# Routed 8-head attention in one straight pipeline over 16 batches, with 64-row score tiles and the shares applied on GpSimd

## The chip, the cores and the metric

One core of one Trainium2 chip runs the whole kernel. The metric is device time in microseconds (us). PE is TensorE, DVE is VectorE, ACT is ScalarE, POOL is GpSimd; PEld is the weight load of PE. SBUF is the working memory; PE writes its products into PSUM, which has eight banks of 128 x 512 fp32.

## What is computed

A small transformer of four pairs of layers, each adding tanh(gate) times a layer of the normalised input to x, for 16 batches of 128 tokens of 128 values. Its layers, in the order of the kernel's stages, are L0A, L0F, L1A, L1F, L2A, L2F, L3A, L3F. The change concerns L2F, attention with a routing of heads:

```python
s = sigmoid(x @ Ws)                     # 8 heads
vals, idx = top_k(s, 3)
scores = zeros_like(s).at[..., idx].set(vals)
q = (x @ Wq) by heads; k, v = halves of (x @ Wkv) by heads   # 8 heads of 64
attn = softmax((q * 64 ** -0.5) @ k.T)
out = attn @ v
proj = out @ Wo + bo                    # per head
return sum over heads of proj * scores
```

## The kernel before

The program is written engine by engine: each engine has its list of instructions, in order, and waits on semaphores for the others. There is no planner; the order of the work is the order in which the lists are written. `x_all` holds x in SBUF throughout. Every stage handles NG = 4 groups of GB = 4 batches.

In L2F (lines 1353 to 1595) the four groups are a loop, with the last turn written out. A group goes like this. PE turns the normalised x (L304) and ACT copies it to `xnT` (L310). PE forms the routing logits (L1504), four projections for q, four for k (L1496) and four for v (L1498), each of 512 columns. ACT evicts q, each bank in two halves of 64 rows (L1386), into a `t_q` of eight slots: every head has its own 128-row slot, whose other 64 rows were zeroed once by POOL (L1891), so that the score product over 128 rows adds nothing from the other head. ACT also evicts half of v (L1388), DVE evicts k and the other half of v (L1432). DVE turns the logits into shares: sigmoid, and a rank of the eight heads by comparing all pairs (L1437 to L1441 and `rank_dve`, L344 to L354).

Then come the heads in eight steps, m = 0 to 7: batch m // 2, and of its eight heads the even ones or the odd ones. PE forms four score products (L1515), DVE their row maxima (L1460), ACT the exponentials with their sums (L1410). DVE takes the reciprocal of the sums, multiplies it by the routing shares and multiplies the weights by the result (L1453 to L1455). PE turns the weights (L1524), ACT copies them to SBUF (L1405), PE forms the weighted values (L1534: four products that all write the same 64-column half). DVE copies a finished batch to SBUF (L1488), PE projects it out with a bias row from the shares (L1544, L1546). After four batches DVE adds the group to x in one instruction (L316). Statistics and normalisation of the next group (L252 to L260, rstd on POOL at L290) stand inside the group.

Before the first group of L2F, PE and DVE also merge the low-rank weights for L3A (L1621 to L1640). L3A itself is written out over its 16 batches, one round per batch, in which each engine works on a different batch.

Of the kernel before, what the change touches and what calls it, by code (L numbers as in the profile page):

```python
# [126 lines left out]
def build(nc, x_in, ctx_in, ctxT_in, cell_in, seq_in, imask_in, imaskT_in, pack_in, out, layers=LAYERS):  # L127
    with ExitStack() as stack:
# [1159 lines left out]
        def l2a_pe(pe):  # L1288
# [56 lines left out]
            with pe.Fori(0, NG - 1) as i:  # L1345
# [7 lines left out]
        areas[0] = AHEAD2  # L1353
        t_q = work(2 * C2, T)
        areas[0] = 0
        t_k = work(C2, T)
        t_v = work(GB * H8, DH64)
        t_sig, t_sel, t_sc = work(GB, H8), work(GB, H8), work(GB, H8)
        t_wide = work(2, GB, 64).rearrange("p k b (e j) -> p k b e j", e=8)
        t_scT = work(GB, S, p=H8)  # L1360
        t_nmax, t_sum, t_r = work(2, 4), work(2, 4), work(2, 4)
        t_p, t_pT = work(2, C2, S), work(2, C2, S)
        t_oT = work(2, C2, S)
        l2f_zeroed, l2f_gate_psum, l2f_e, l2f_sc, l2f_psum, l2f_by_act, l2f_by_dve, l2f_s_psum, l2f_max, l2f_scT_psum, l2f_scT, \
            l2f_exp, l2f_p, l2f_pT_psum, l2f_pT, l2f_oT_psum, l2f_oT = (
                sem(f"l2f_{n}") for n in "zeroed gate_psum e sc psum by_act by_dve s_psum max scT_psum scT "
                "exp p pT_psum pT oT_psum oT".split())
        NH = 2 * GB

        def l2f_out(n):  # L1370

            if n < 2 * C2:
                return t_k[:, n // 2, :]
            return t_v[:, (n - 2 * C2) * H8:(n - 2 * C2 + 1) * H8, :]

        def l2f_in(n):
            a = bank[1 + n % 4][:, :]
            return a if n < 2 * C2 else a.rearrange("p (h d) -> p h d", d=DH64)

        def l2f_act(act, ended):  # L1380
            def projected(i, n):
                act.wait_ge(l2f_psum, i * 12 + n + 1)
                if n < 2 * C2:
                    for half in range(2):
                        rows = slice(DH64 * half, DH64 * (half + 1))
                        last = act.activation(t_q[rows, n + half, :], l2f_in(n)[rows], ACT.Copy, scale=DH64 ** -0.5)  # L1386
                else:
                    last = act.activation(l2f_out(n), l2f_in(n), ACT.Copy)  # L1388
                last.then_inc(l2f_by_act, 1)

            def ahead(i):
                turned_act(act, L2F, i)
                act.wait_ge(l2f_gate_psum, i + 1)
                act.activation(t_sig, bank[0][:, 0:GB * H8].rearrange("p (b h) -> p b h", b=GB), ACT.Exp, scale=-1.0)\
                   .then_inc(l2f_e, 1)
                projected(i, 0)
                projected(i, 2)

            def turn(i, last_turn):
                for n in range(4, 2 * C2, 2):  # L1400
                    projected(i, n)

                def turned_p(m):
                    act.wait_ge(l2f_pT_psum, i * NH + m + 1)
                    act.activation(t_pT[:, m % 2, :, :], by4(1 + m % 2), ACT.Copy).then_inc(l2f_pT, 1)  # L1405

                for m in range(NH):
                    act.wait_ge(l2f_max, i * NH + m + 1)
                    for c in range(C2):
                        last = act.activation(t_p[:, m % 2, c, :], by4(6 + m % 2)[:, c, :], ACT.Exp,  # L1410
                                              bias=t_nmax[:, m % 2, c:c + 1], accum_out=t_sum[:, m % 2, c:c + 1])
                    last.then_inc(l2f_exp, 1)
                    if m < 2:
                        projected(i, 2 * C2 + 2 * m)
                    if m:
                        turned_p(m - 1)
                turned_p(NH - 1)
                if not last_turn:
                    ahead(i + 1)

            act.wait_ge(l2f_zeroed, 1)
            ahead(0)
            with act.Fori(0, NG - 1) as i:
                turn(i, False)
            turn(NG - 1, True)

        def l2f_dve(dve, ended):
            weights(dve, 5)

            def projected(i, n):  # L1430
                dve.wait_ge(l2f_psum, i * 12 + n + 1)
                dve.tensor_copy(l2f_out(n), l2f_in(n)).then_inc(l2f_by_dve, 1)  # L1432

            def ahead(i):

                dve.wait_ge(l2f_e, i + 1)
                ended(dve.tensor_scalar(t_sig, t_sig, 1.0, None, ALU.add))  # L1437
                ended(dve.reciprocal(t_sig, t_sig))
                rank_dve(dve, ended, t_sig, t_sel, (t_wide[:, 0], t_wide[:, 1]), TOP2,
                         (lambda: projected(i, 1), lambda: projected(i, 3), nothing))  # L1440
                dve.tensor_tensor(t_sc, t_sig, t_sel, ALU.mult).then_inc(l2f_sc, 1)  # L1441

            def body(i, stats, apply):
                last = isinstance(i, int)
                for n in range(5, 2 * C2, 2):
                    projected(i, n)
                stats()

                def normed(m):

                    b, half = divmod(m, 2)
                    dve.wait_ge(l2f_exp, i * NH + m + 1)
                    ended(dve.reciprocal(t_r[:, m % 2, :], t_sum[:, m % 2, :]))  # L1453
                    ended(dve.tensor_tensor(t_r[:, m % 2, :], t_r[:, m % 2, :], t_sc[:, b, half::2], ALU.mult))
                    dve.tensor_tensor(t_p[:, m % 2, :, :], t_p[:, m % 2, :, :], bc(t_r[:, m % 2, :], C2, -S), ALU.mult)\  # L1455
                       .then_inc(l2f_p, 1)

                for m in range(NH):
                    dve.wait_ge(l2f_s_psum, i * NH + m + 1)
                    dve.tensor_reduce(t_nmax[:, m % 2, :], by4(6 + m % 2), AX_X, ALU.max, negate=True)\  # L1460
                       .then_inc(l2f_max, 1)
                    if m == 1:
                        projected(i, 2 * C2 + 1)
                        projected(i, 2 * C2 + 3)
                        dve.wait_ge(l2f_scT_psum, i + 1)
                        dve.tensor_copy(t_scT, by4(0)[0:H8]).then_inc(l2f_scT, 1)
                        dve.wait_ge(l2f_sc, i + 1)
                    if m:
                        normed(m - 1)
                    if m > 1 and m % 2 == 1:  # L1470
                        l2f_out_dve(dve, i, m // 2 - 1)
                    if m == 6:
                        apply()
                normed(NH - 1)
                l2f_out_dve(dve, i, GB - 1)
                if not last:
                    ahead(i + 1)
                update_dve(dve, L2F, i, 5)

            l3a_merge_dve(dve, ended)  # L1480
            ahead(0)
            ended.straight_over()
            over_groups_dve(dve, ended, L2F, 27, body)

        def l2f_out_dve(dve, i, b):

            dve.wait_ge(l2f_oT_psum, i * GB + b + 1)
            dve.tensor_copy(t_oT[:, b % 2, :, :], by4(3 + b % 2)).then_inc(l2f_oT, 1)  # L1488

        def l2f_pe(pe):  # L1490
            def projection(i, n):
                if n >= 4:
                    pe.wait_ge((l2f_by_act, l2f_by_dve)[n % 2], i * 6 + (n - 4) // 2 + 1)
                if n < 2 * C2:
                    w = W(("l2_Wq", "l2_Wk")[n % 2], n // 2 * 128, 128)
                    last = pe.matmul(bank[1 + n % 4][:, :], w, xnT[:, :, :], start=True, stop=True)  # L1496
                else:
                    last = pe.matmul(bank[1 + n % 4][:, :], xnT[:, n - 2 * C2, :], W("l2_Wv"), start=True, stop=True)  # L1498
                last.then_inc(l2f_psum, 1)

            def ahead(i):
                pe.wait_ge(xnT_ready, turned(L2F) + i + 1)
                for b in range(GB):
                    last = pe.matmul(bank[0][:, b * H8:(b + 1) * H8], xnT[:, b, :], W("l2_Ws"), start=True, stop=True)  # L1504
                last.then_inc(l2f_gate_psum, 1)
                projection(i, 0)
                projection(i, 1)

            def turn(i, last_turn):
                def scores(m):  # L1510
                    b, half = divmod(m, 2)
                    if m >= 2:
                        pe.wait_ge(l2f_exp, i * NH + m - 1)
                    for c in range(C2):
# [4 lines left out]
                def turn_p(m):  # L1519
                    pe.wait_ge(l2f_p, i * NH + m + 1)  # L1520
                    if m >= 2:
                        pe.wait_ge(l2f_pT, i * NH + m - 1)
# [620 lines left out]
```

## Time and profile before

| | |
|---|---|
| median of 3 runs | 948.44 us (945.69 to 948.49) |
| profiled execution | 946.12 us |
| span of its instructions | 944.3 us, mean granted clock of PE 0.796 |
| PE, PEld, DVE, ACT, POOL busy | 665.4, 437.7, 543.1, 330.7, 126.7 us |

The profiled execution is one run with the hardware profiler; its span goes from its first to its last instruction. Lines as L1515 are those of the kernel. "Idle before" is the time an engine stood before an instruction, with the instruction that released it. The granted clock is a share of 2.4 GHz. A matmul's end is modelled, so the distance between starts says more of PE than its busy time. In a table of stretches the busy times stand in the order PE, PEld, DVE, ACT, POOL, each with its count of instructions, and behind them the granted clock.

### The profile page before, as it was taken

To read this page: it belongs to the slowest core of one execution; us is meant where nothing else is said; L and a number is where in the kernel's file an instruction comes from. 1 tells how busy PE (TensorE), PEld (TensorE's weight loads), DVE (VectorE), ACT (ScalarE), POOL (GpSimd) and SP (SyncE) were. 2 spreads that over 40 slices of the span, in tenths; PEclk is the share of its full clock that TensorE was granted. 3 is DMA by queue.
4 is the path that set the end of the run, shared out by engine and by line. 5 is a ranking of instruction groups with operands and counts; after the bars stand their busy time and mean duration, and the time that the engine had idled before them with its cause. 6 is when DMAs were issued, how large, how long until landed. Compare 5 with 4: busy or idle time off the path is not lost.

```text
span 944.3 us, 11729 instructions
## 1 busy us (share of the span) xinstructions
PE 665.4 (70%) x3999; PEld 437.7 (46%) x3999; DVE 543.1 (58%) x1245; ACT 330.7 (35%) x731; POOL 126.7 (13%) x125
## 2 busy tenths in 40 slices
PE   2654900645507777867889868988989789897797
PEld 1443400612203334326778736675857456564454
DVE  2575698399995666433445577565664344545233
ACT  2221675500003433433222226454554344442211
POOL 1110600055402122024001000002000000000000
PEclk9775955767767888775555569999999899999889
DMA  9200000000000000000000000000000000000001
GB/s 375 87 0 1 0 0 0 0 1 1 0 0 0 0 0 0 1 0 1 0 0 0 1 0 1 1 0 0 0 1 1 1 1 2 1 2 1 1 1 45
DMA packets 2197, 12.45 MB, mean 13 GB/s; under 512 B 240, under 2 KB 624, under 8 KB 1008
## 3 DMA queue, kind: packets, MB, share of 16 engines
q1 hardware_dynamic: 2160, 11.96, 3.1%
q8 instruction: 23, 0.38, 0.2%
q14 instruction: 14, 0.11, 0.0%
HBM read 10.91 MB, written 1.05 MB: 13 GB/s over the span
## 4 chain that ended last, share of the span: by engine, by line
issue 68%; DVE 11%; PE 9%; POOL 7%; ACT 2%; DMA 1%; POOLq 0%; DVEq 0%; SPq 0%; ACTq 0%
POOL area L780 3%; PE bank L701 2%; PE bank L713 2%; DVE xn L260 1%; POOL area L915 1%; DMA area<-in_seq 1%; PE bank L304 1%; DVE area L671 1%; DVE area L662 1%; DVE f_amax L672 1%; DVE f_amax L663 1%; DVE area L974 1%; PE bank L500 1%; DVE area L572 1%; DVE x_all L316 1%
## 5 line engine op out<-in xcount | busy, mean ns | idle before, releaser
L290 POOL TENSOR_TENSOR rstd<-var,minus_half 128x4 f32<-128x4 f32 x28 | 30.2, 1077 | 592.1 <-DVE var L243 592.1
L1701 DVE TENSOR_REDUCE area<-bank 128x8 f32<-128x1024 f32 x32 | 38.9, 1221 | 73.9 <-PE bank L1778 73.9
L829 PE MATMUL bank<-area,pack 128*128 128x512 f32 x64 | 37.1, 746 | 36.4 <-POOL area L780 25.2
L304 PE MATMUL bank<-pack,xn 128*128 128x128 f32 x96 | 20.5, 351 | 56.7 <-DVE xn L260 22.7
L713 PE MATMUL bank<-area 128*128 128x128 f32 x96 | 14.7, 328 | 55.3 <-DVE area L679 55.3
L260 DVE TENSOR_SCALAR xn<-x_all,mean,rstd 128x128 f32 (+1 forms) x112 | 48.4, 519 | 4.7 <-POOL rstd L290 4.6
L310 ACT ACTIVATE area<-bank 128x512 f32<-128x512 f32 (+1 forms) x12 | 7.2, 596 | 123.3 <-PE bank L304 123.3
L1410 ACT ACTIVATE area<-bank,area 128x128 f32<-128x128 f32 x128 | 45.2, 372 | 12.5 <-DVE area L1460 11.4
L304 PEld LDWEIGHTS bank<-pack,xn 128*128 128x128 f32 x96 | 14.0, 179 | 67.0 <-issue 35.9
L1682 ACT ACTIVATE area<-bank 128x1024 f32<-128x1024 f32 x32 | 31.0, 1021 | 32.9 <-PE bank L1788 32.9
L829 PEld LDWEIGHTS bank<-area,pack 128*128 128x128 f32 x64 | 15.2, 245 | 57.7 <-DVE area L798 34.4
L713 PEld LDWEIGHTS bank<-area 128*128 128x128 f32 x96 | 14.3, 242 | 56.3 <-DVE area L679 56.3
L1025 PE MATMUL bank<-pack,area 128*128 128x512 f32 x64 | 37.9, 677 | 0.0
L1534 PE MATMUL bank<-area 128*64 128x128 f32 x256 | 34.8, 279 | 4.2 <-ACT area L1405 4.2
L1515 PE MATMUL bank<-area 128*128 128x128 f32 x256 | 33.8, 278 | 4.4 <-DVE area L1432 4.4
L1768 PE MATMUL bank<-c_mask,identb 128*128 128x512 bf16 x128 | 35.2, 400 | 1.9 <-ACT area L1666 1.9
L868 ACT ACTIVATE area<-bank 128x512 f32<-128x512 f32 x32 | 19.1, 597 | 45.3 <-PE bank L1025 26.7
L915 POOL TENSOR_TENSOR area<-area 128x512 f32<-128x512 f32 x16 | 20.7, 1292 | 104.4 <-DVE area L974 97.6
L974 DVE TENSOR_TENSOR area<-area 128x512 f32<-128x512 f32 x32 | 21.3, 690 | 23.1 <-POOL area L915 12.8
L1515 PEld LDWEIGHTS bank<-area 128*128 128x128 f32 x256 | 30.8, 192 | 8.0 <-ACT area L1386 7.6
L780 POOL TENSOR_TENSOR area<-ctx,k_rot 128x512 f32 (+1 forms) x32 | 33.8, 1091 | 0.0
L1323 PE MATMUL bank<-xnT,area 32*128 32x128 f32 x128 | 33.1, 436 | 0.0
(326 smaller groups left out, 1623.4 us busy)
## 6 DMA issues: line engine op xcount, KB each, us to landing
pack<-in_pack SPq DMA_DIRECT2D x1, 1607.0 KB, 19.9
pack<-in_pack SPq DMA_DIRECT2D x1, 1276.5 KB, 16.3
pack<-in_pack SPq DMA_DIRECT2D x1, 1092.0 KB, 18.2
x_all<-in_x SPq DMA_DIRECT2D x1, 1024.0 KB, 4.8
area<-in_cell SPq DMA_DIRECT2D x1, 1024.0 KB, 7.2
area<-in_seq SPq DMA_DIRECT2D x1, 1024.0 KB, 9.2
ctxT<-in_ctxT SPq DMA_DIRECT2D x1, 1024.0 KB, 11.0
ctx<-in_ctx SPq DMA_DIRECT2D x1, 1024.0 KB, 13.1
```

The source lines that it names most:

```text
L260: last = dve.tensor_scalar(xn[:, b, :], group(x_all, i, b, 1), mean[:, b:b + 1], rstd[:, b:b + 1], ALU.subtract, ALU.mult)
L304: last = pe.transpose(by4(0)[:, b, :], src[:, b, :], W("ident"))
L713: last = pe.matmul(by4(1 + k)[:, b, :], q[:, c, b * 128:b * 128 + 128], f_wT[:, 6 + c, :], start=(c == 0), stop=(c == C0 - 1))
L780: pool.tensor_tensor(r_kv[:, n, :].rearrange("p (h e d) -> p h e d", h=8, e=DH8), l1a_half(v, n, True), l1a_half(k, n, False), ALU.mult).t ...
L829: pe.matmul(bank[n][:, :], W("causalT"), r_kv[:, n, :], start=True, stop=True)\
L1025: pe.matmul(bank[4 + m % 2][:, :], e_x1[:, b, :], W("l1_expertT", half * 512, 512), start=False, stop=True)\
L1323: mm = pe.matmul(by4(6 + h % 2)[:, b, :], m_kT[rows, b, :], xnT[rows, b, :], start=True, stop=True)
L1410: last = act.activation(t_p[:, m % 2, c, :], by4(6 + m % 2)[:, c, :], ACT.Exp, bias=t_nmax[:, m % 2, c:c + 1], accum_out=t_sum[:, m % 2, c ...
L1515: last = pe.matmul(by4(6 + m % 2)[:, c, :], t_q[:, 2 * c + half, b * S:(b + 1) * S], t_k[:, c, b * S:(b + 1) * S], start=True, stop=True)
L1534: last = pe.matmul(by4(3 + b % 2)[DH64 * half:DH64 * (half + 1), c, :], t_v[:, b * H8 + 2 * c + half, :], t_pT[:, m % 2, c, :], start=True ...
L1701: dve.tensor_reduce(most[:, 2 * half:2 * half + 2, :], two(2 * half).rearrange("p r (s k) -> p r s k", s=4), AX_X, ALU.max, negate=True).t ...
L1768: pe.matmul(by4(k + r), identb[:, :], c_mask[:, which, :].unsqueeze(1).to_broadcast([128, 4, S]), start=True, stop=False)
```

## The change

L2F becomes one straight pipeline over 16 batches, in rounds, as L3A is. In round b, PE forms the scores of batch b + 1, turns and weighs batch b - 1, and projects out batch b - 2; three of the next group's twelve projections go between these. In detail:

- `t_q` has four slots in place of eight and no zeroed rows. Scores multiply 64 rows; even heads (rows 0 to 63) and odd heads (rows 64 to 127) alternate and go to two banks. The weighted values alternate between the two 64-column halves.
- The product of weights and shares moves from DVE to POOL, per half batch. The copy of the turned weights moves from ACT to DVE.
- q is evicted in one instruction; DVE takes five evictions per group (k and one v), ACT seven.
- The rank takes fewer steps. x is updated batch by batch, 128 columns each.
- `t_k`, `t_v`, `t_q`, `t_p` and others have two buffers each. x of the first group is turned after the last update of L2A.
- The merge for L3A goes in two parts to rounds 1 and 5; POOL's memsets for L3A go between share products.

The core of the diff, the new lists of PE, DVE and POOL, and the merge:

```diff
-                    for c in range(C2):
-                        last = pe.matmul(by4(6 + m % 2)[:, c, :], t_q[:, 2 * c + half, b * S:(b + 1) * S],
-                                         t_k[:, c, b * S:(b + 1) * S], start=True, stop=True)
+            def scores(b):
...
+                for c in range(C2):
                     for half in range(2):
                         rows = slice(DH64 * half, DH64 * (half + 1))
+                        last = pe.matmul(by4(2 * (b % 2) + half)[:, c, :], t_q[i % 2][rows, c, n * S:(n + 1) * S],
+                                         t_k[i % 2][rows, c, n * S:(n + 1) * S], start=True, stop=True)
+                last.then_inc(l2f_s_psum, 1)
...
+                for c in range(C2):
+                    for half in range(2):
+                        last = pe.matmul(by4(6)[DH64 * half:DH64 * (half + 1), c, :], t_v[i % 2][:, n * H8 + 2 * c + half, :],
+                                         t_pT[:, half, c, :], start=True, stop=True)
+                last.then_inc(l2f_oT_psum, 1)
...
+            for b in range(B + 2):
+                i, n = divmod(b, GB)
+                slots = l2f_slots(b)
+                if b + 1 < B:
+                    scores(b + 1)
+                if slots:
...
+                    project(*slots[0], SLOT[0])
+                if 1 <= b <= B:
...
+                    turn_p(b - 1, 0)
+                if slots:
...
+                    if b >= 2:
+                        pe.wait_ge(l2f_oT, b - 1)
+                    project(*slots[1], SLOT[1])
+                if 1 <= b <= B:
...
+                    turn_p(b - 1, 1)
+                if slots:
+                    l2f_moved(pe, *slots[0])
+                    project(*slots[2], SLOT[2])
+                if b >= 2:
+                    if b <= B:
+                        pe.wait_ge(l2f_pT, 2 * (b - 1) + 1)
...
+                    out(b - 2)
+                if 1 <= b <= B:
...
+                    weighted(b - 1)
...
+                if n == 0 and i < NG:
+                    turn_scores(i, 5)
+                if b in (1, 5):
+                    l3a_merge_pe(pe, b // GB)
+                if n == 2 and i + 1 < NG:
+                    gates(i + 1, 5)
+                if n == 3 and i + 2 < NG:
+                    turn_x(i + 2, 5)
```

On DVE, where `move` is an eviction of a projection, `shares` the reciprocal and the product with the routing shares, `turned_p` the copy of turned weights, and `route` the rank (compare, compare equal, mask, add, sum, and one instruction that compares and multiplies):

```diff
+                if b + 1 < B:
+                    maxima(b + 1, 0)
+                    maxima(b + 1, 1)
...
+                if 1 <= b <= B:
+                    turned_p(b - 1, 0)
...
+                if b < B:
+                    shares(b, 0)
+                if 1 <= b <= B:
+                    turned_p(b - 1, 1)
...
+                    if n == 1:
...
+                        norm_stats_dve(dve, ended, *then)
+                    if n == 2:
+                        norm_apply_dve(dve, *then)
+                if n == 3 and i + 1 < NG:
+                    route(i + 1)
+                if b >= 2:
+                    update(b - 2)
+                if b < B:
+                    shares(b, 1)
+                if 1 <= b <= B:
+                    out(b - 1)
...
+                if b in (1, 5):
+                    l3a_merge_dve(dve, ended, b // GB)
```

On POOL:

```diff
-            pool.memset(t_q[:, :, :], 0.0).then_inc(l2f_zeroed, 1)
...
+            def shared_out(b, half):
+                pool.wait_ge(l2f_r, 2 * b + half + 1)
+                p = t_p[b % 2][:, half, :, :]
+                pool.tensor_tensor(p, p, bc(t_r[b % 2][:, half, :], C2, -S), ALU.mult).then_inc(l2f_p, 1)
```

## Rows read from the trace of the kernel before

**Rows 1.** Table of stretches in L2F: us, then busy us and instructions by engine, clock.

```profile
551.88:565.88 14.00, 13.12 (x30) 7.23 (x31) 9.48 (x29) 4.93 (x9) 0.00 (x0) 0.72 0.00 1
565.88:608.97 43.09, 38.96 (x240) 28.28 (x241) 26.68 (x69) 22.65 (x84) 1.01 (x1) 1.00 0.00 1
...
695.10:729.24 34.14, 30.21 (x212) 23.93 (x211) 20.33 (x52) 17.23 (x74) 1.01 (x1) 1.00 0.00 1
```

**Rows 2.** Waits in the first full group: total us, times, longest us.

```profile
ACT area L1405 <- PE bank L1524: 10.0, 8, 3.5
...
PEld bank L1515 <- ACT area L1386: 3.8, 2, 2.1
```

**Rows 3.** Order in time in L2F, PE: start us, us, engine, line, instruction.

```profile
574.74 0.66 PE L1524 MATMUL bank<-pack,area 128*128 128x128 f32 x4 [0.89 <-DVE area L1455]
575.24 1.06 PE L1515 MATMUL bank<-area 128*128 128x128 f32 x8
576.22 1.09 PE L1534 MATMUL bank<-area 128*64 128x128 f32 x8
```

**Rows 4.** Order in time in a round of L3A, PE.

```profile
770.85 1.08 PE L1797 MATMUL bank<-area 128*32 128x128 f32 x32
771.86 1.04 PE L1768 MATMUL bank<-c_mask,identb 128*128 128x512 bf16 x4
772.83 1.15 PE L1788 MATMUL bank<-area 32*128 32x256 f32 x16
```

**Rows 5.** Order in time around the start of L2F, PE and DVE.

```profile
543.78 1.09 PE L304 MATMUL bank<-pack,xn 128*128 128x128 f32 x4
...
553.75 0.41 DVE L1635 TENSOR_TENSOR c_left<-c_left,c_mid 1x256 f32<-1x256 f32 x1
...
556.07 4.24 PE L1496 MATMUL bank<-xnT,pack 128*128 128x512 f32 x5
...
559.62 5.41 PE L1496 MATMUL bank<-xnT,pack 128*128 128x512 f32 x12
```

**Rows 6.** Instructions by line, DVE and ACT, and order in time on DVE.

```profile
L1488 DVE COPY area<-bank 128x512 f32<-128x512 f32 x4 | 2.8, 692 | 7.4 <-PE bank L1534 7.4
...
L344 DVE TENSOR_TENSOR area<-area 128x256 f32<-128x256 f32 x1 | 0.4, 426 | 0.0
...
L1410 ACT ACTIVATE area<-bank,area 128x128 f32<-128x128 f32 x32 | 11.3, 372 | 2.9 <-DVE area L1460 2.6
...
L1717 DVE SCALAR_TENSOR_TENSOR x_all<-bank,tg,x_all 128x128 f32<-128x128 f32 x16 | 5.5, 344 | 2.6 <-PE bank L1811 2.6
...
565.68 0.86 DVE L252 BATCH_NORM_STATS2 stats<-x_all 128x6 f32 x4
...
567.31 1.35 DVE L1460 TENSOR_REDUCE area<-bank 128x4 f32<-128x512 f32 x2
...
573.61 0.15 DVE L1453 RECIPROCAL area<-area 128x4 f32<-128x4 f32 x1
...
573.99 0.69 DVE L1455 TENSOR_TENSOR area<-area 128x512 f32<-128x512 f32 x1
```

**Rows 7.** Instructions by line on POOL, whole span: busy us, mean ns, idle before.

```profile
L915 POOL TENSOR_TENSOR area<-area 128x512 f32<-128x512 f32 x16 | 20.7, 1292 | 104.4 <-DVE area L974 97.6 <-PE bank L1035 6.8
...
L1883 POOL TENSOR_SCALAR pack<-pack 128x512 f32<-128x512 f32 x2 | 4.1, 2033 | 0.2
```

**Rows 8.** Order in time: normalisation beside POOL in L1F, and alone in L2F.

```profile
305.70 2.11 DVE L260 TENSOR_SCALAR xn<-x_all,mean,rstd 128x128 f32 x4
...
305.96 1.26 POOL L915 TENSOR_TENSOR area<-area 128x512 f32<-128x512 f32 x1 [1.50 <-DVE area L974]
...
587.15 1.11 DVE L260 TENSOR_SCALAR xn<-x_all,mean,rstd 128x128 f32 x4
```

**Rows 9.** Table of stretches: inside L2A and inside L3A.

```profile
466.00:495.00 29.00, 25.41 (x112) 21.74 (x112) 14.58 (x47) 8.71 (x27) 1.01 (x1) 0.50 0.00 0
760.00:860.00 100.00, 88.58 (x1114) 56.29 (x1113) 45.97 (x101) 43.11 (x64) 3.02 (x3) 0.97 0.01 2
```

More of the change, by code:

```diff
@@ L1348, in l2a_pe @@
             heads(NG - 1, True)
-        areas[0] = AHEAD2
-        t_q = work(2 * C2, T)
         areas[0] = 0
[L1356 to L1363, printed above, removed]
@@ new lines, in build @@
+        assert areas[0] <= AHEAD3
+        areas[0] = AHEAD3 + 4736
+        t_q = [work(C2, T) for _ in range(2)]
+        t_p = [work(2, C2, S) for _ in range(2)]
+        t_pT = work(2, C2, S)
+        t_oT = [work(C2, S) for _ in range(2)]
+        t_scT = [work(GB, S, p=H8) for _ in range(2)]
+        t_gt, t_ge = (work(GB, 64).rearrange("p b (e j) -> p b e j", e=8) for _ in range(2))
+        t_xT = [xnT[:, :, :], work(GB, S)]
+        l2f_gate_psum, l2f_e, l2f_sc, l2f_psum, l2f_by_act, l2f_by_dve, l2f_s_psum, l2f_max, l2f_scT_psum, l2f_scT, \
+            l2f_exp, l2f_r, l2f_p, l2f_pT_psum, l2f_pT, l2f_oT_psum, l2f_oT, l2f_y, l2f_updated = (
+                sem(f"l2f_{n}") for n in "gate_psum e sc psum by_act by_dve s_psum max scT_psum scT "
+                "exp r p pT_psum pT oT_psum oT y updated".split())
@@ L1399, in turn @@
[L1399 to L1408, printed above, removed]
-                    for c in range(C2):
[L1410 to L1483, printed above, removed]
@@ new lines, in out @@
+            def out(b):
+                i, n = divmod(b, GB)
+                if n == 0:
+                    pe.wait_ge(l2f_scT, i + 1)
+                pe.matmul(bank[4][:, 0:S], t_scT[i % 2][:, n, :], W("l2_bo"), start=True, stop=False)
+                pe.wait_ge(l2f_oT, b + 1)
+                for c in range(C2):
+                    last = pe.matmul(bank[4][:, 0:S], t_oT[b % 2][:, c, :], W("l2_Wo", c * 128, 128),
+                                     start=False, stop=(c == C2 - 1))
+                last.then_inc(l2f_y if n < GB - 1 else y_ready, 1)
@@ new lines, in updated @@
+            def updated(b):
+                i, n = divmod(b, GB)
+                if n < GB - 1:
+                    pe.wait_ge(l2f_updated, i * (GB - 1) + n + 1)
+                else:
+                    pe.wait_ge(x_updated, X0 + 4 * L2F + i + 1)
+            weights(pe, 5)
+            begun(pe, L2F, 0)
+            turn_x(0, 5)
+            pe.wait_ge(xnT_ready, turned(L2F) + 1)
+            for n, item in enumerate(ITEMS[:8]):
+                if n >= 4:
+                    l2f_moved(pe, 0, ITEMS[n - 4])
+                project(0, item, FIRST[item])
```

430 lines of the change are left out of this document (276 added, 154 removed).

## The prediction

> **What bounds the kernel now.** I read the table of stretches first, then the waits and the groups of instructions inside one repeating stretch, then its order in time. Only the stage L2F (8-head routed attention) is rewritten. It runs from the last update of L2A, which ends at 551.9 us, to its own last update, which ends at 729.2 us: 177.3 us. It has four groups of four batches: a lead-in of 14.0 us, then 43.1 us for a full group (two more like it follow) and 34.1 us for the last, which has no following group to project [rows 1]. In a full group PE is busy 39.0 of 43.1 us, DVE 26.7, ACT 22.7, POOL 1.0, at the full clock of 2.4 GHz (1.00). So PE is the bound of the stage. The waits agree: ACT stands for PE 10.0 us in one place alone, and the longest single wait of PE is 2.1 us [rows 2]. What shortens PE's list, and does not lengthen the others beyond it, shortens the stage.
>
> **PE's list, per batch.** An fp32 product is two recorded instructions. Scores and weighted values (L1515, L1534) are 8 products each per batch, 16 instructions. Eight of 128 columns take 0.98 us from their start to the next group's (575.24 to 576.22), four turning instructions 0.50 [rows 3]. So a batch pays 2 x 0.98 for scores, 2 x 1.0 for weighted values, 2 x 0.50 for turning.
>
> After the change the scores use 64 rows, alternating row halves and banks; the weighted values alternate column halves. No row of before has two 64-wide tiles in alternation. The nearest are the 32-wide ones of L3A: 32 instructions take 1.01 us to the next start, 0.032 each, against 0.122 for a full product [rows 3, 4]. Four tiles in turn overlap nearly fourfold, so I take twofold for two: 16 instructions at 0.061, 1.0 us. The same rows price the change of tile form: four bf16 products of 512 columns between narrow tiles take 0.97 us to the next start, where four times 0.22 (half of an fp32 instruction's 0.44, below) would be 0.88; so about 0.1 us, inside the 1.0. Bounds: 0.5 (fourfold) to 2.0 (no overlap) for each of the two; I take 1.0, as the measured overlap follows the number of tiles.
>
> Projections are 12 products of 512 columns per group, 0.44 us per instruction at the full clock [rows 5], 0.88 per product; the new order has three per batch, 2.6. The output product is unchanged, ten instructions of 128 columns at 0.122 to 0.14, 1.4. Turned scores 0.4, gates 1.0 and turned x 0.5 are 1.9 per group. Per batch: 1.0 + 2.6 + 1.0 + 1.4 + 1.0 + 0.45 = 7.45; per group **29.8**, against 39 before.
>
> **DVE's list, per batch.** Off it goes the multiplication of the weights by their shares (L1455, 0.69, twice); on it comes the copy of the turned weights, twice, which ACT did (L1405); the nearest DVE row for such a copy is L1488, 0.69 [rows 6]. The largest exchange is even. A batch has two maxima (1.35 together), two copies of turned weights (1.38), two pairs of reciprocal and product for the shares (0.38 each, 573.61 to 573.99), an output copy 0.69, and an update of 128 columns at 0.34, as L1717 [rows 6]: 4.5. A group adds five evictions of projections (3.45), a copy of turned scores 0.7, statistics 1.63 (565.68 to 567.31), normalisation 1.11 [rows 8] and routing: five of the six 256-element steps that stood there (L344, 0.43), and four short ones, 3.0. That is 9.9. Per group 4 x 4.5 + 9.9 = **28.0**: little more than before, but now nearly as long as PE's list.
>
> **ACT and POOL.** ACT loses eight copies per group and the eviction of q in two halves, and keeps 32 exponentials, 11.3 us or 2.8 per batch [rows 6]; with 7 evictions per group, at most 0.69 each as on DVE, it has about 4.1 us per batch, covered by PE's 7.45. POOL gets the products by shares, two of 128x512 per batch. The nearest rows are L915 at 1.29 and, the slowest of that size, L1883 at 2.03 [rows 7]; an operand broadcast over 128 columns has no row. I take 1.29, so 2.6 us per batch, covered. Its latency is covered too: the second half's product starts at the end of a round of DVE, and PE asks for it some 2.5 us into its next round, behind scores, two projections and the first half. At 2.03 PE would wait about 0.7 us in each round.
>
> **How the lists mesh.** I placed the instructions in order, engine by engine. In a round PE turns the weights of the batch before between projections; DVE's copies follow; the weighted product needs both copies; DVE's output copy needs the weighted product; PE's second projection of the next round waits for that output copy. This ring has 0.9 + 0.5 + 0.9 + 1.4 + 1.0 on PE and 0.7 on DVE, 5.4 us, shorter than either list. The round with routing makes DVE late by about 1.1 us and the next one catches up. I take **30.5** per group: PE's list, and 0.7 that the two lose on each other.
>
> The sum for the stage:
> - Lead-in. The L3A merge and the gates leave its start. Added: the turning of x for the first group, which stood before L2A's end (543.78) and now waits for the last update: 1.1 us at the low clock, 0.6 for ACT's copy. Then eight projections, three at 1.7 us, since the clock is at 1.2 GHz until about 559, and five at 0.88 [rows 5]: 9.5. Then eviction 0.7, scores 1.1, maxima 1.4, statistics 1.6, routing 3.0, an eviction 0.7, normalisation 1.1, turned x 0.5. PE's first scores inside the loop start 21.5 us after the stage begins.
> - Twelve rounds with projections: 3 x 30.5 = 91.5; less 3.5, as round 0 has no weights to turn or weigh; plus 3.2 for the L3A merge, now in rounds 1 and 5 on the engine that is nearly full (seven dependent steps of up to 0.41 us [rows 5] and the merges). 91.2.
> - Four rounds without projections. PE has 4.6 us; DVE's order decides: two maxima, copy, shares, copy 3.15, then PE's weighted product 1.1, output copy 0.7, other work 0.9 on average. 5.9 each, 23.6.
> - Two draining rounds: 6.5.
> - Waits between DVE and POOL (below): 2.0.
>
> Sum 144.8, against 177.3: **32.5 us less**. The profiled execution took 946.1 (span 944.3), which gives 913.6; carried to the median of 948.4 it is 915.9. I say **915**.
>
> Edits costed at nothing: the memset of t_q, gone from POOL (1.0 us busy per group); POOL's memsets for L3A, now between share products, where POOL is free over 4 us per round (at most 2 us each if it were not); the loop made straight, since L3A runs unrolled with PE busy 88.6 of 100 us [rows 9].
>
> **A rule against the change.** In L1F four normalisations took 2.11 us on DVE where a POOL product of 1.26 us began beside them, and 1.11 in L2F with POOL idle [rows 8]: the POOL product held them up for most of its length. The Trainium skill (SBUF — State Buffer, "SBUF: two separate sides") says that the port pair shared by the two is an exclusive lock: a POOL instruction, or a DVE instruction that uses both ports or has two SBUF inputs, holds it for its whole length and the other blocks. The rows agree; by that rule every statistics, normalisation and routing step beside a share product would wait.
>
> **Rivals.**
> - *DVE and POOL stop each other.* In the main case DVE loses 2 us over the stage, as a copy of 0.7 us stands between each share and the next exposed step. If share products take 2.0 us (L1883), and shares, normalisation or routing wait for them, the loss is the 0.7 us of PE and 0.4 of DVE in each round, 18 us: 932. For: [rows 8]. Against: copies from PSUM and maxima, most of DVE's list, read nothing that POOL's products touch. If DVE lost all 2.6 us in every round, it would be 955, an end that I hold unlikely. 0.12.
> - *The half tiles do not overlap.* Scores and weighted values stay at 2.0 each, PE has 9.45 per round, a group 37.8: 3 x 7.3 + 4 x 1 + 1 more, 942. Against: [rows 4]. 0.08.
> - *The clock falls, and the kernel gets slower.* In L2A PE is busy 25.4 of 29 us with 32-row and 33-column products, at 0.50, 1.2 GHz; L3A, with 32-wide tiles among 512-column products, is at 0.97 [rows 9]. The new L2F has more narrow tiles and less PE work than the old. At 1.2 GHz PE would need 14.9 us a round: 12 x 14.9 + 4 x 9.2 + 28 = 244, 66 more, 1012. It decides from a mean clock of about 0.73 in the rounds, where PE's 108 us there fill the 147 that break even. For: PE waits in the lead-in and the last rounds. Against: three 512-column projections and full-size turning in each round. 0.05.
>
> **How the numbers follow.** Forecast 0.75, contention 0.12, no overlap 0.08, clock 0.05. Low end: if PE alone set every round (12 x 7.1 + 4 x 4.6) with a lead-in of 20 and 6.5 to drain, the stage would take 130: 900. The high end takes in the contention case and leaves out no overlap and the clock: 934. All cases but the clock are faster by far more than 0.3%, about what a measurement of this kernel can tell from no change: faster 0.94, within 0.3% 0.01, slower 0.05.
>
> **What would show it.** Scores and weighted values: 16 instructions in about 1.0 us. PE and DVE both above 85% busy in rounds 2 to 11, 7.4 to 7.8 us per round, clock 1.00. POOL's products at 1.3 us, landed before PE's turn. It would be wrong if a round took over 8.5 us, if PE waited for POOL, if normalisation or routing grew by POOL's length, or if the clock showed 0.50 past the lead-in. L3A and L3F should keep their lengths.

## Result, and the profile after

The changed kernel takes **910.99 us** (median of 4 runs, 909.32 to 912.23) against 947.20 (4 runs, 945.69 to 948.49): the ratio is 0.9613, 95% interval [0.9599, 0.9627], 36 us less. The prediction said 915 in 900 to 934. The profiled execution took 912.23 us, its span is 909.7 us. The page's first row, busy time of each engine with its share of the span:

```profile
PE 635.5 (70%) x3999; PEld 409.4 (45%) x3999; DVE 539.1 (59%) x1245; ACT 304.9 (34%) x687; POOL 156.2 (17%) x156
```

PE has 30 us less work than before, ACT 26 less, POOL 30 more, DVE about the same. L2F runs from 554.06 us (end of the last update of L2A) to 696.97 (end of its own): 142.9 us, where it was 177.3. In front of it the span is 2.2 us longer, behind it (L3A, L3F) 2.4 shorter: 212.7 against 215.1; the kernels of the experiments, whose lists are the same there, differ by as much among themselves (551.7 to 554.6 in front, 210.9 to 216.4 behind). So the stage holds the whole gain. The table of stretches of L2F, with the columns of [rows 1]: lead-in, rounds 0 to 3, 4 to 7, 8 to 11, the four rounds without projections, the drain.

```profile
554.06:575.12 21.06, 16.25 (x56) 8.46 (x56) 9.85 (x30) 4.97 (x9) 1.01 (x1) 0.82 0.00 0
575.12:604.76 29.64, 29.45 (x202) 19.24 (x201) 23.93 (x63) 16.02 (x73) 8.26 (x8) 0.93 0.01 1
604.76:637.36 32.60, 31.94 (x243) 21.58 (x242) 28.56 (x76) 16.13 (x73) 11.64 (x12) 1.00 0.00 1
637.36:667.96 30.60, 30.60 (x238) 20.92 (x237) 25.34 (x67) 17.96 (x84) 11.29 (x12) 1.00 0.01 2
667.96:690.56 22.60, 18.72 (x191) 15.02 (x189) 16.83 (x46) 9.67 (x54) 8.52 (x9) 1.00 0.00 1
690.56:696.97 6.41, 5.41 (x46) 4.21 (x44) 3.37 (x6) 0.00 (x0) 0.83 (x1) 1.00 0.00 0
```

In the fourth row PE is busy 30.60 of 30.60 us. Nothing that another engine does can shorten these rounds; only PE's own list can (e7 takes 2.5 us off DVE's busy time here, and they keep their length). In the fifth row PE has 3.9 us free: there it waits. Order in time of PE in round 9, which answers to [rows 3]:

```profile
645.16 1.16 PE L1593 MATMUL bank<-area 64*128 64x128 f32 x16
646.26 1.12 PE L1563 MATMUL bank<-area,pack 128*128 128x512 f32 x2
647.22 0.60 PE L1600 MATMUL bank<-pack,area 128*128 128x128 f32 x4
647.65 1.02 PE L1563 MATMUL bank<-area,pack 128*128 128x512 f32 x2
648.52 0.60 PE L1600 MATMUL bank<-pack,area 128*128 128x128 f32 x4
648.95 1.02 PE L1563 MATMUL bank<-area,pack 128*128 128x512 f32 x2
649.91 0.48 PE L1619 MATMUL bank<-pack,area 8*128 8x128 f32 x2
650.32 1.16 PE L1622 MATMUL bank<-pack,area 128*128 128x128 f32 x8
651.41 1.09 PE L1611 MATMUL bank<-area 128*64 128x128 f32 x16
652.43 1.16 PE L1593 MATMUL bank<-area 64*128 64x128 f32 x16
```

Read the starts: the 16 score instructions (L1593) take 1.10 us to the next start, the 16 of the weighted values (L1611) 1.02; before, eight took 0.98 [rows 3], so 16 took 1.96. The round is 7.27 us long. The waits of PE in the stage (total us, times, longest):

```profile
...
PE bank L1569 <- DVE xn L260: 3.9, 1, 3.9
PE bank L1619 <- DVE area L1488: 2.8, 4, 1.0
PE bank L1600 <- POOL area L2020: 1.2, 3, 0.7
...
```

The first is the lead-in's chain on DVE. The second is the copy of the turned weights, three of its four times in the rounds without projections. PE waits for POOL's share products (L2020) three times, 1.2 us in all, each time behind round 11. Groups of instructions on POOL and DVE, with their mean in ns, answer to [rows 6, 7]:

```profile
L2020 POOL TENSOR_TENSOR area<-area 128x512 f32<-128x512 f32 x32 | 33.3, 1039 | 74.1 <-DVE area L1481 74.1
L1488 DVE COPY area<-bank 128x512 f32<-128x512 f32 x32 | 22.0, 686 | 1.0 <-PE bank L1600 1.0
```

### The profile page after: what moved, and what is told of

Same layout as the page of the kernel before. It is cut to its first block, busy times and chain, and to the rows that moved or that the text cites. A ratio compares the mean times of both kernels' runs of the same rounds, so it can differ in the third digit from the quotient of the medians.

```text
span 909.7 us, 11488 instructions
## 1 busy us (share of the span) xinstructions
PE 635.5 (70%) x3999; PEld 409.4 (45%) x3999; DVE 539.1 (59%) x1245; ACT 304.9 (34%) x687; POOL 156.2 (17%) x156
## 4 chain that ended last, share of the span: by engine, by line
PE 36%; issue 34%; DVE 19%; POOL 6%; ACT 3%; DMA 1%; DVEq 0%; POOLq 0%; SPq 0%; ACTq 0%
PE bank L1323 4%; POOL area L780 3%; PE bank L1338 3%; PE bank L1563 3%; PE bank L1622 2%; PE bank L1593 2%; PE bank L713 2%; PE bank L701 2%; DVE xn L260 2%; PE bank L304 1%; DVE area L1826 1%; POOL area L915 1%; PE bank L1611 1%; PE bank L1893 1%; DMA area<-in_seq 1%
## 5 line engine op out<-in xcount | busy, mean ns | idle before, releaser
L304 PE MATMUL bank<-pack,xn 128*128 128x128 f32 x80 | 18.4, 372 | 57.6 <-DVE xn L260 22.8
L713 PE MATMUL bank<-area 128*128 128x128 f32 x96 | 14.9, 330 | 55.1 <-DVE area L679 55.1
L260 DVE TENSOR_SCALAR xn<-x_all,mean,rstd 128x128 f32<-128x128 f32 (+1 forms) x112 | 46.8, 480 | 4.7 <-POOL rstd L290 4.6
L1422 ACT ACTIVATE area<-bank,area 128x128 f32<-128x128 f32 x128 | 45.0, 377 | 8.1 <-DVE area L1458 8.1
L2020 POOL TENSOR_TENSOR area<-area 128x512 f32<-128x512 f32 x32 | 33.3, 1039 | 74.1 <-DVE area L1481 74.1
L1807 ACT ACTIVATE area<-bank 128x1024 f32<-128x1024 f32 x32 | 31.0, 1021 | 31.2 <-PE bank L1913 31.2
L713 PEld LDWEIGHTS bank<-area 128*128 128x128 f32 x96 | 14.5, 244 | 56.1 <-DVE area L679 56.1
L915 POOL TENSOR_TENSOR area<-area 128x512 f32<-128x512 f32 x16 | 20.7, 1292 | 104.4 <-DVE area L974 97.7
L974 DVE TENSOR_TENSOR area<-area 128x512 f32<-128x512 f32 x32 | 21.3, 690 | 23.5 <-POOL area L915 12.8
L868 ACT ACTIVATE area<-bank 128x512 f32<-128x512 f32 x32 | 19.1, 597 | 45.5 <-PE bank L1025 26.7
L1140 ACT ACTIVATE area<-bank,area 128x128 f32<-128x128 f32 x64 | 18.2, 368 | 36.6 <-PE bank L1319 36.6
L1323 PEld LDWEIGHTS bank<-xnT,area 32*128 32x128 f32 x128 | 28.4, 323 | 3.1 <-issue 3.1
```

What stands on the lines that cost most here:

```text
L260: last = dve.tensor_scalar(xn[:, b, :], group(x_all, i, b, 1), mean[:, b:b + 1], rstd[:, b:b + 1], ALU.subtract, ALU.mult)
L304: last = pe.transpose(by4(0)[:, b, :], src[:, b, :], W("ident"))
L713: last = pe.matmul(by4(1 + k)[:, b, :], q[:, c, b * 128:b * 128 + 128], f_wT[:, 6 + c, :], start=(c == 0), stop=(c == C0 - 1))
L1323: mm = pe.matmul(by4(6 + h % 2)[:, b, :], m_kT[rows, b, :], xnT[rows, b, :], start=True, stop=True)
L1422: last = act.activation(t_p[b % 2][:, half, c, :], by4(2 * (b % 2) + half)[:, c, :], ACT.Exp, bias=t_nmax[b % 2][:, half, c:c + 1], accum_ ...
L1807: act.activation(c_e[b % 2][:, 2 * half:2 * half + 2, :], two(4 + 2 * half), ACT.Exp).then_inc(l3a_e, 1)
```

## The experiments

Theory: the stage is shorter because two 64-wide tiles in alternation overlap on PE, and DVE can be kept off the bound only because POOL takes the share product. Rivals: the order of the halves does not matter and the gain is that of the straight pipeline; DVE and POOL hold each other up; what is lost is lost in the lead-in and at the ends. Every edit is made to the changed kernel. "Stage" is L2F in the profiled execution, one for each run; the changed kernel's own two differ by 0.7 us.

| run | edit | us (median) | ratio to before | stage |
|---|---|---|---|---|
| changed | | 910.99 | 0.9613 [0.9599, 0.9627] | 142.9 |
| e1 | halves one after the other | 927.68 | 0.9796 [0.9778, 0.9814] | 158.9 |
| e5 | halves apart | 944.34 | 0.9975 [0.9963, 0.9988] | 177.0 |
| e2 | share product on DVE | 923.85 | 0.9755 [0.9739, 0.9771] | 152.3 |
| e3 | POOL's work twice | 913.71 | 0.9647 [0.9620, 0.9673] | 144.4 |
| e4 | lead-in reordered | 909.80 | 0.9606 [0.9589, 0.9624] | 139.8 |
| e6 | early rows | 913.37 | 0.9650 [0.9634, 0.9666] | 142.4 |
| e7 | half the copies on ACT | 910.46 | 0.9619 [0.9605, 0.9633] | 140.7 |
| e8 | e4, e6, e7 | 905.14 | 0.9556 [0.9536, 0.9576] | 138.1 |
| e9 | e4, e7 | **904.14** | 0.9535 [0.9518, 0.9552] | 137.1 |
| e10 | none | 910.99 | 0.9606 [0.9590, 0.9622] | 143.6 |

### e1: the halves one after the other

```diff
-                for c in range(C2):
-                    for half in range(2):
+                for half in range(2):
+                    for c in range(C2):
```

in `scores` and in `weighted`.

> Both kinds of narrow products lose their alternation: four products of one half, then four of the other. Theory (the alternation halves PE's time for them, and PE sets the rounds): 16 instructions take 2.0 us to the next start instead of 1.05 to 1.1, so each of the 16 rounds grows by 1.8 to 1.9 us, less 1 us or so in the last four where PE has room: 911 + 24 to 30 = 935 to 941. Rival (the saving comes from the straight pipeline, and the tiles matter little as the weight loads bound them): 911 to 916.

Measured: 927.68, 16.7 us more. The direction is the theory's, the size is not: order in time of PE around scores and weighted values.

```profile
644.70 1.58 PE L1611 MATMUL bank<-area 128*64 128x128 f32 x16
646.21 0.66 PE L1569 MATMUL bank<-pack,xn 128*128 128x128 f32 x4
646.80 1.71 PE L1593 MATMUL bank<-area 64*128 64x128 f32 x16
648.43 0.70 PE L1563 MATMUL bank<-area,pack 128*128 128x512 f32 x1
```

Weighted values take 1.51 us to the next start, scores 1.63: neither 1.0 nor 2.0. Times 16 batches, (0.49 + 0.53) x 16 = 16.3, about the loss (16.0 in the stage). So the halves still overlap in part though they stand one behind the other. To price no overlap at all they had to be kept apart by other work.

### e5: the halves apart

```diff
-                    scores(b + 1)
+                    scores(b + 1, (0,))
...
                     project(*slots[0], SLOT[0])
+                    if b + 1 < B:
+                        scores(b + 1, (1,))
...
+                    weighted(b - 1, 0)
                 if b >= 2:
...
                     out(b - 2)
                 if 1 <= b <= B:
-                    weighted(b - 1)
+                    weighted(b - 1, 1)
```

In the rounds without projections the scores' halves stand directly one behind the other, as in e1.

> The two 64-wide halves are kept apart by full-size work: the scores of the odd heads stand behind the first projection of the round, the weighted values of the odd heads behind the output product. So no half can run beside the other. Theory (in the straight order of the run before, the second half began while the first half's products were still under way, which gave back half of the loss): with full-size work between, each half takes 8 x 0.117 to 0.122, so scores and weighted values cost 1.9 to 2.0 us each instead of 1.09 and 1.03, and two more changes of tile form at about 0.1: per batch +1.9 to +2.1, over 15 batches +28 to +32, 938 to 943 us. Row maxima also start a projection later, which may add a little. Rival (the straight order was already free of overlap, and its loss is all there is): no more than 16.7 over the changed kernel, 926 to 930.

Measured: 944.34, 33.4 more. Order in time of PE:

```profile
643.84 1.16 PE L1593 MATMUL bank<-area 64*128 64x128 f32 x8
644.92 1.13 PE L1561 MATMUL bank<-pack,xnT 128*128 128x512 f32 x2
645.98 1.16 PE L1593 MATMUL bank<-area 64*128 64x128 f32 x8
647.07 0.66 PE L1601 MATMUL bank<-pack,area 128*128 128x128 f32 x4
...
649.81 1.09 PE L1612 MATMUL bank<-area 128*64 128x128 f32 x8
650.83 0.48 PE L1621 MATMUL bank<-pack,area 8*128 8x128 f32 x2
...
652.33 1.09 PE L1612 MATMUL bank<-area 128*64 128x128 f32 x8
653.35 0.66 PE L1569 MATMUL bank<-pack,xn 128*128 128x128 f32 x4
```

Each half takes 1.02 to 1.09 by itself: as long as both halves together when they alternate. The theory holds, with a loss just over its range. Rounds 8 to 11 of this kernel, with the columns of the table of stretches:

```profile
653.93:693.85 39.92, 39.83 (x238) 27.82 (x237) 25.01 (x68) 18.93 (x89) 11.29 (x12) 1.00 0.00 1
```

They take 39.9 us for 30.6, and PE is busy for all but 0.1 of them: the loss there is PE's own, and the later start of the row maxima costs nothing. Of the 2.33 us per round, scores take 1.07 (2.17 for 1.10), weighted values 1.02 (2.04 for 1.02), and 0.24 lies in the full-size work between them; the projection between the score halves takes 1.06 for 0.96. Without the overlap the stage is 177.0 us, the length it had before, and the time is a quarter of a per cent below before: what else the change gains and loses then nearly cancels.

### e2: the share product back on DVE

```diff
+                p = t_p[b % 2][:, half, :, :]
+                dve.tensor_tensor(p, p, bc(t_r[b % 2][:, half, :], C2, -S), ALU.mult).then_inc(l2f_p, 1)
```

in `shares`; POOL's product goes.

> The product of weights and shares goes back to DVE, twice 0.6 to 0.7 us per round, and POOL only keeps the normalisation. Theory (PE's list is full at 30.6 us per group, DVE's at 25 to 28 is next): DVE comes to 30 to 33 us per group, so both lists are full and their waits on each other add up: 2 to 4 us per full group, 1.3 us per round in the last four, where DVE's order decides: 911 + 11 to 17 = 922 to 928. Rival (POOL and DVE stop each other on SBUF, so that the move earns nothing): 908 to 914.

Measured: 923.85, 12.9 more: inside the theory's range, but not by its sum. The stretches of rounds 8 to 11 and of the rounds without projections:

```profile
640.37:671.59 31.22, 30.92 (x237) 20.97 (x237) 29.27 (x76) 17.98 (x84) 3.14 (x4) 1.00 0.01 2
671.59:698.00 26.41, 21.05 (x178) 16.87 (x178) 22.16 (x52) 9.70 (x54) 0.00 (x0) 0.87 0.00 1
```

DVE is at 29.3 of 31.2 us, against 25.3 of 30.6, and PE at 30.9: the two nearly tie, and these four rounds lose only 0.6; rounds 0 to 3 and 4 to 7 lose 0.8 and 1.8, where the theory said 2 to 4 for each such group. More is lost where DVE's order decides: 26.4 against 22.6 in the rounds without projections, part of it at a lower clock (0.87). The stage is 9.4 longer, 1.5 of that in the lead-in, where the lists are the same. Of the rest of the span, the part behind the stage is 3.7 longer (216.4 against 212.7), where the lists are the same too: that the time met the forecast is in part luck. POOL's product is what keeps DVE clear of PE.

### e3: POOL's work twice

```diff
+                ended(pool.tensor_tensor(spare, group4(ctx, 0), bc(headshare, C2, -S), ALU.mult))
```

behind each share product; it computes a product that nobody reads.

> POOL writes a second, useless product of the same size to a spare tile after each share product; nothing but POOL waits for it. It reads SBUF, so it can stop DVE where a POOL product can. Theory (POOL has slack and the contention is small): normalisation, routing and the shares' pair wait up to 1 us more in some rounds, but PE's list still sets the full groups: 911 + 1 to 6 = 912 to 917. Rival (each POOL product costs DVE and the chain its own length): 32 products of 1.04 us, +20 to +33, 931 or more.

Measured: 913.71, 2.7 more. Groups of instructions on POOL in the stage:

```profile
L2024 POOL TENSOR_TENSOR area<-area 128x512 f32<-128x512 f32 x32 | 33.3, 1042 | 46.8 <-DVE area L1482 46.5
L2025 POOL TENSOR_TENSOR spare<-ctx,minus_half 128x512 f32<-128x512 f32 x32 | 33.3, 1041 | 0.0
```

33 us more of POOL beside DVE cost 1.5 us of the stage. The contention rival, which wanted 20 us or more, falls.

### e4: the lead-in reordered

```diff
-            route(0)
             move(0, "v2", FIRST["v2"])
             norm_apply_dve(dve, L2F, 1)
+            route(0)
```

> In the lead-in, DVE normalises the next group's x before it routes the first group, no longer behind it. Theory (PE stands 3.9 us there for the normalisation, and its clock falls to 1.2 GHz for 6.8 us because of that): PE waits 1 us or less, the clock stays, and round 0 no longer runs at half clock: 911 - 3 to - 6 = 905 to 908. Rival (the shares of the first batch, which need the routing, are the next to be late): 910 to 911.

Measured: 909.80 (908.71 to 910.80), 1.2 less, short of the theory's 905 to 908. In the trace the low clock went as expected, and the wait became shorter, though not 1 us or less. First two stretches of this kernel, lead-in and rounds 0 to 3:

```profile
551.70:571.51 19.81, 17.27 (x56) 8.65 (x56) 7.85 (x24) 4.97 (x9) 1.01 (x1) 0.80 0.00 0
571.51:599.27 27.76, 27.49 (x201) 17.90 (x200) 25.94 (x69) 16.02 (x73) 8.25 (x8) 1.00 0.01 1
```

The stage is 3.1 us shorter (19.8 and 27.8 for 21.1 and 29.6), PE's wait for the normalised x 1.7 instead of 3.9. The runs' median shows little of it; by time alone this run is not decided.

### e6: rows early

```diff
+            l3a_rows_dve(dve, ended)
             for item in ("k0", "k1", "k2", "k3"):
                 move(0, item, FIRST[item])
```

The function holds the merge's steps on DVE that need no product of PE; they leave rounds 1 and 5.

> The steps of the L3A merge on DVE that need no product of PE (the bias row and its split, the masks) stand in the lead-in, where DVE waits for the first k. Theory (round 5 is long because these steps stand in a full DVE list and PE waits for the copy behind them): round 5 falls from 9.27 to about 7.5 us, and the time by 1.5 to 2, to 909. Rival (PE's list is the bound and DVE catches up): same, 911.

Measured: 913.37, 2.4 *more*; both theories missed. The round that was meant, called round 5 above, is round 6 by the kernel's own count: DVE runs these steps behind its list of round 5, and PE feels them in the round from 620.24 to 629.51. It did fall, from 9.27 us to 8.26, the length of round 10, which forms the gates as it does and has no merge; the stage fell by 0.5, no more than two executions of one kernel differ by. What grew, in the one profiled execution, is what follows the stage, and its lists are the same. The first 20 us of L3A, in the changed kernel and then in this one:

```profile
696.97:716.97 20.00, 15.31 (x121) 8.01 (x121) 5.89 (x16) 7.51 (x11) 1.01 (x1) 0.91 0.01 2
```

```profile
694.67:714.67 20.00, 15.34 (x97) 7.98 (x101) 4.54 (x13) 7.12 (x10) 1.01 (x1) 0.74 0.00 1
```

The granted clock is 0.74 in place of 0.91: between its two levels, 0.50 (1.2 GHz) and 1.00, that is 10.4 of 20 us at the lower one (0.26 x 2 x 20) instead of 3.6. Behind the stage this kernel takes 216.2 us, the changed one 212.7.

### e7: half of the copies on ACT

```diff
+            def turned_p(b):
+                act.wait_ge(l2f_pT_psum, 2 * b + 1)
+                if b >= 1:
+                    act.wait_ge(l2f_oT_psum, b)
+                act.activation(t_pT[:, 0, :, :], by4(4), ACT.Copy).then_inc(l2f_pTa, 1)
```

on ACT, after the first exponentials of each round; DVE copies the second half only.

> ACT copies the first half of the turned weights, in place of DVE. Theory (PE is the bound in the rounds with projections, DVE in the four without): rounds 2 to 11 keep their length within 0.1 us each; the rounds without projections, where PE waits 0.97 us each for the second half's copy, lose 0.5 to 0.9 us each: -2 to -4, 907 to 909. Rival (DVE, as full as PE, holds back rounds 2 to 11 as well): -6 or more, below 905. Second rival (ACT's copy stands behind exponentials and comes later than DVE's): +1 to +6.

Measured: 910.46, no difference to be told. Rounds 8 to 11 keep 30.6 us, as PE's bound says. The rounds without projections do fall, two of them from 7.24 and 5.68 us to 6.56 and 4.96, and the stage by 2.2; the median does not show it.

### e8, e9 and e10: together, and the changed kernel once more

e8 is the three edits above, e9 those of e4 and e7, e10 the changed kernel beside e9 on the same chip.

> The reordered lead-in, the early rows and ACT's copy of the first half, together. Theory: the savings stand in different stretches (lead-in, round 5, last four rounds) and add up: 1 to 3, 1.5 to 2 and 2 to 4, 903 to 906 us. Rival (PE's list is the bound nearly everywhere): 908 to 911.

> The reordered lead-in and ACT's copy, without the early rows. Theory (parts' savings within the stage add up, 3.1 and 2.2 of its 142.9 us by their traces, and the rest of the span comes out as the low clock at the start of L3A falls, 3 to 10 us long): stage 137.5 to 139, time 905 to 909; round 5 keeps 8.8 to 9.3 us. Rival (the early rows are what makes the combination fast): stage 140 or more, time 909 to 911.

> The changed kernel once more, on the same chip as the run beside it: 909 to 912, stage 143, low clock at the start of L3A some 3 to 4 us. If it came out at 905 to 907, the combination would have gained by the chip and not by its edits.

Measured: 905.14, **904.14** and 910.99. e9 beats both kernels, by 6.9 us against e10. Table of stretches of e9, divided as for the changed kernel, with the last rounds and the drain in one, and then the first 20 us of L3A:

```profile
553.79:573.67 19.88, 17.33 (x56) 8.65 (x56) 7.86 (x24) 4.97 (x9) 1.01 (x1) 0.80 0.00 0
573.67:601.26 27.59, 27.41 (x202) 17.88 (x201) 24.24 (x66) 17.59 (x76) 8.26 (x8) 1.00 0.01 1
601.26:633.44 32.18, 31.82 (x244) 21.55 (x243) 26.04 (x72) 18.19 (x77) 11.64 (x12) 1.00 0.00 1
633.44:664.03 30.59, 30.59 (x237) 20.92 (x237) 22.81 (x63) 19.58 (x85) 11.30 (x12) 1.00 0.01 1
664.03:690.92 26.89, 24.06 (x234) 19.23 (x232) 17.29 (x47) 12.75 (x61) 9.35 (x9) 1.00 0.01 1
690.92:710.92 20.00, 14.80 (x124) 7.74 (x125) 6.90 (x16) 8.63 (x12) 1.01 (x1) 1.00 0.01 2
```

Lead-in 1.2, first rounds 2.0, last rounds and drain 2.1 (26.9 for 29.0) less; rounds 8 to 11 the same 30.6, though DVE lost 2.5 us there. The stage's 5.8 us are e4's 3.1 and e7's 2.2 added, within 0.5. Stage and time came out a little below what was expected (137.5 to 139, 905 to 909); e8 met its range, though the early rows, one of the three savings that it counts, are not seen to give any. So the rival that the early rows make the difference falls: they add nothing. The medians of e4 and e7 alone show 1.2 and 0.5 of their 3.1 and 2.2 us, though the spans of their profiled executions show it all (906.6 and 907.0 against 909.7). But the changed kernel's profiled execution is the slowest of its four runs, and e7's the fastest of its five; runs of one kernel differ by 0.8 to 5.5 us, and the clock behind the stage moves by some of that (below). So what e4 and e7 save alone is shown in the stage, and in the time it is not settled.

## Why the prediction was right, point by point

- **The bound, and half tiles at 1.0 us.** Right. 16 instructions take 1.10 and 1.02; e5 shows that eight alone take as long, so alternation gives the second half for nothing. The estimate came from the number of tiles in the 32-wide rows [rows 4]. The Trainium skill (TensorEngine Tiling (Array Packing), "Theoretical Speedup") allows up to 2x where a dimension is 64 or less; the trace agrees: 2.17 us apart (two times 1.08 and 1.09) against 1.10 is 1.97. Against the 1.96 of before, the gain is 1.8, since eight half-size instructions between full-size work take 1.08 and eight full-size ones took 0.98.
- **PE's list, 29.8 per group.** Slightly short: 30.6 in rounds 8 to 11, and these have no turning of x, which I had counted. Turning cost 0.43, not 0.50; projections 0.87 to 0.96 each, 2.8 a round, not 2.6; the output product 1.50, not 1.4. The 0.7 that I set aside for the meshing of PE and DVE does not exist in the fourth row of the table, where PE never stands: 30.5 was right by luck, as two errors offset. A group that turns x pays 0.59 more.
- **DVE's list, 28.0 per group.** Too long: 25.3 busy, 83% and not over 85%. The durations were right (copies 0.69, maxima 1.29 a pair), but the next instruction begins before the end of one: in rounds 8 to 11 the durations add up to 28.5. Order in time on DVE where rounds 5 and 6 meet, with a step of the merge:

```profile
621.01 0.92 DVE L1758 CAST c_row<-pack 1x256 bf16<-1x256 f32 x1
...
623.99 1.28 DVE L1458 TENSOR_REDUCE area<-bank 128x4 f32<-128x512 f32 x2
625.18 0.68 DVE L1488 COPY area<-bank 128x512 f32<-128x512 f32 x1
625.78 0.68 DVE L1454 COPY area<-bank 128x512 f32<-128x512 f32 x1
```

  Two copies start 0.60 us apart with 0.68 each; I summed durations where starts were wanted, and set the sum beside the 26.7 of before, which is busy time.
- **Twelve rounds, 91.2.** 92.8. The term for the merge, 3.2, was a little too large: with these steps ahead of the maxima it made round 6 9.27 long against 8.26 for round 10, its like, and with the 0.4 of PE in round 5 (7.68 against 7.27), 0.25 in round 2 (8.51 against 8.26) and PE's 1.06 in round 1 it comes to 2.7. Round 1 is still 0.30 shorter than round 9 (6.97 against 7.27), since it has no output product, 1.5, which I had left in. The term for round 0 erred the other way: it took 6.3, 1.5 less than round 8 and not 3.5 less, for the reason in the last section.
- **Lead-in 21.5, last four rounds 23.6, drain 6.5.** 21.1, 22.6, 6.4. The lead-in's terms as written add up to 21.3. In its second profile (e10) the kernel's lead-in took 22.6, as the low clock that reaches in from L2A lasted longer (the first projections took 10.1 us for 8.6), so that 21.1 is near by some luck. The lead-in ends with a chain on DVE, as placed: PE waits 3.9 us for it. In the last rounds the copies on DVE decide, as forecast; e7 shows it.
- **Waits between DVE and POOL, 2.0.** More than I took, but hidden. In order of time, a share product and the normalisation beside it:

```profile
657.04 1.04 POOL L2020 TENSOR_TENSOR area<-area 128x512 f32<-128x512 f32 x1 [2.64 <-DVE area L1481]
657.48 1.44 DVE L260 TENSOR_SCALAR xn<-x_all,mean,rstd 128x128 f32<-128x128 f32 x4
```

  1.44 where it takes 1.11 alone [rows 8]: 0.33 of the 0.60 us that were left of the product. By the rule of the Trainium skill cited in the prediction (SBUF — State Buffer, "SBUF: two separate sides") a DVE instruction that uses both ports or has two SBUF inputs is held up while the product holds the pair. The trace agrees in so far as some steps are held until the product ends (the first normalisation instruction of this pair ends 0.08 us behind it); but not every step that I named is. e2, without share products on POOL, gives the lengths alone; the first step of the routing, in the changed kernel and in e2:

```profile
L1466 DVE TENSOR_SCALAR area<-area 128x32 f32<-128x32 f32 x4 | 2.1, 535 | 0.0
```

```profile
L1466 DVE TENSOR_SCALAR area<-area 128x32 f32<-128x32 f32 x4 | 0.7, 171 | 0.0
```

  Beside it the normalisation grew from 340 to 400 ns an instruction, the small product in each pair for the shares (L1481) from 163 to 182, and two steps of the merge from 0.29 and 0.28 us to 1.16 and 0.92 (the one above, part of round 6's excess). That is an estimated 4.5 us of DVE over the stage, from these lengths and their counts. The statistics were not held: they take 0.86 us alone and in e3 beside a product. Copies from PSUM and maxima were not either (686 and 683 ns for 681 and 682). It costs little because PE is the bound: e3 doubled POOL's work for 1.5 us of the stage. POOL's product took 1.04 us; I took 1.29 from one with a full second operand.
- **The sum.** 144.8 forecast, 142.9 measured; the stage saved 34.4 us, and 32.5 was said. The difference is mostly the last rounds (1.0), the lead-in (0.4) and the 2.0 for contention, whose cost lies inside the rounds, less 1.6 lost in the twelve rounds. The rival without overlap, 942, was priced well, though its group was 37.8 and e5's takes 39.9: e5 measured 944.34. The rival that the clock falls for good did not come, but its small form did.
- **The signs of being wrong.** Four of them came, in a small form: rounds 2 and 6 took 8.51 and 9.27 us, over the 8.5 named; PE waited for POOL, 1.2 us; the routing's first step grew, by 0.36 us of POOL's 1.04; and the low clock reached past the lead-in, into round 0. None of them moved the bound off PE: it is busy 31.94 of 32.60 us in rounds 4 to 7, which hold round 6, and all of rounds 8 to 11.

## What to carry to other kernels

Products that fill half of the array should alternate halves, product by product: here that is worth nearly the whole gain, and writing the same products half by half gives back 16.7 us of it, with other work between the halves 33.4. Before moving work off an engine, find the stretches where it is the bound: POOL's help was needed, ACT's copies paid only where PE had nothing else to do. Judge an edit of a few microseconds by its own stage and by its time, since the clock of the next stage can move as much.

## What the runs showed of the hardware that was not expected

**A wait of PE can be followed by a low clock.** The order in the lead-in of the changed kernel: from 570.17 to 574.11 PE stands, 3.94 us, for the normalised x. The stretch around the end of that wait, with the columns of the tables above:

```profile
572.00:579.00 7.00, 4.89 (x22) 3.34 (x23) 3.22 (x9) 1.99 (x9) 0.00 (x0) 0.54 0.00 0
```

0.54 is nearly all at the lower level; the scores of batch 1 in it took 2.08 us, and round 0 6.3. With the wait cut to 1.7 us (e4) the clock stayed at 1.00 and round 0 took 4.4. So the wait cost its own length and about 1.9 us more. The same wait, 3.92 to 3.94 us, stands in e1, e2, e3, e5, e6, e7 and e10, and a low stretch follows it in each, shorter in some: in e10 round 0 took 5.5 us, 1.1 more than in e4. In e8 and e9, with 1.7 us, round 0 takes 4.4 as in e4. A low stretch can also stand in the first 20 us of L3A, whose lists are the same in all of these kernels. Its length differs from run to run, of one kernel too: 3.6 us in the changed kernel's first profile and none in its second (e10, where 3 to 4 had been expected), 10.4 in e6, none in e9. PE's two long waits there, 1.9 and 2.6 us, are the same in these four, so that they alone do not decide it. What does was not tried.

**Halves written one after the other still overlap in part:** 1.63 and 1.51 us (e1), between 1.1 together and 2.1 apart. The second half's products begin before the first half's have ended, though they stand behind them in PE's list: in one such group of e1, nine of the 16 instructions had begun 0.76 us after the first, and eight alone take 1.02 us (e5).
